# One power per head for both norms, a second value half one score later, and a new TensorE order in linear attention

### What is the reference?

```python
def _L2_attn_b_ref(x, wq, wk, wv, wo, q_norm_w, k_norm_w, rope_cos, rope_sin):   # 16 heads of 128
    q, k, v = (heads of x @ w.T)
    q, k = rmsnorm(q, q_norm_w), rmsnorm(k, k_norm_w)
    q, k = apply_rope(q, ...), apply_rope(k, ...)
    scores = 50 * tanh((q @ k^T) * scale / 50)           # causal mask, softmax, @ v, then @ wo.T

def _L1_attn_a_ref(hidden_states, Wq, Wk, Wog, Wig, Wo, g_norm_w):
    o = _gla_chunk(softmax(x @ Wq.T), sigmoid(x @ Wk.T), x, gf)     # chunks of 64 tokens, a state between them
    go = o @ Wog.T + x @ Wig.T
    on = o * lax.rsqrt(jnp.mean(o * o, axis=-1, keepdims=True) + EPS) * g_norm_w
    return (on * (go * jax.nn.sigmoid(go))) @ Wo.T
```

### What does the change do?

In the softcapped attention v1 and s8 change places in the list of steps, the two powers of 8 columns become one of 16 columns after t0, and their two semaphores one. In the linear attention the calls of TensorE, ScalarE and VectorE are put in another order; each does what it did.

```diff
-STEPS = "s0 s1 q0 s2 k0 o0 s3 q1 o1 s4 k1 o2 s5 o3 s6 m0 v0 s7 t0 v1 s8 s9 s10 b0 s11 b1 o4 o5 o6 o7".split()
+STEPS = "s0 s1 q0 s2 k0 o0 s3 q1 o1 s4 k1 o2 s5 o3 s6 m0 v0 s7 t0 s8 v1 s9 s10 b0 s11 b1 o4 o5 o6 o7".split()
...
-                def invert(h, e, of, done):
+                def invert(h, e):
                     pool.wait_ge(turned_kept, h + 1)
-                    nc.gpsimd.tensor_tensor(inverse[e][:, of], turned[:, of], power[:, of], ALU.pow).then_inc(done, 1)
+                    nc.gpsimd.tensor_tensor(inverse[e][:], turned[:], power[:], ALU.pow).then_inc(inverted, 1)
...
                             if kt >= 4 * half:
                                 mask(h, kt)
-                            if more and kt == 4:
-                                invert(h + 1, 1 - e, slice(NT, 2 * NT), k_inverted)
                         elif more and step[0] in "qk":
                             square(h + 1, 1 - e, step)
                         elif more and step[0] == "t":
-                            invert(h + 1, 1 - e, slice(0, NT), q_inverted)
+                            invert(h + 1, 1 - e)
...
                     if kind == "b":
-                        pe.wait_ge(q_inverted, h + 1)
+                        pe.wait_ge(inverted, h + 1)
...
             turn_output(0)
+            add_states(3)
             finish_gate(0)
             output(2)
-            add_states(3)
             turn_output(1)
+            output(3)
             finish_gate(1)
-            output(3)
             start_gate(2)
             turn_output(2)
+            start_gate(3)
             finish_gate(2)
+            turn_output(3)
             turn_gated(0)
+            finish_gate(3)
+            turn_gated(1)
             project(0)
-            turn_gated(1)
-            start_gate(3)
-            turn_output(3)
-            finish_gate(3)
+            turn_gated(2)
             project(1)
-            turn_gated(2)
+            turn_gated(3)
             project(2)
-            turn_gated(3)
             project(3)
...
             keep_turned(1)
+            keep_output(3)
+            square(2)
             gate(1)
-            square(2)
-            keep_output(3)
             keep_turned(2)
-            gate(2)
             square(3)
             keep_turned(3)
+            gate(2)
             gate(3)
...
             keep_gated(0)
+            multiply(2)
             keep_gated(1)
-            multiply(2)
+            multiply(3)
             add(0)
             keep_gated(2)
-            multiply(3)
             add(1)
             keep_gated(3)
```

More of the change, by code:

```diff
@@ L1463, in capped_attention @@
             made, kept, filled = st.sem("made"), st.sem("kept"), st.sem("filled")
-            squares_summed, meaned = st.sem("squares_summed"), st.sem("meaned")
-            q_inverted, k_inverted = st.sem("q_inverted"), st.sem("k_inverted")
+            squares_summed, meaned, inverted = st.sem("squares_summed"), st.sem("meaned"), st.sem("inverted")
             scored, capped, exped, masked = st.sem("scored"), st.sem("capped"), st.sem("exped"), st.sem("masked")
@@ L1654, in cap @@
                     if u == 0:
-                        act.wait_ge(k_inverted, h + 1)
+                        act.wait_ge(inverted, h + 1)
                     act.wait_ge(exped, h * NU + (u - 3 + 1 + THREE))
@@ L1693, in first_inverse @@
                     dve.wait_ge(rooted, 1)
-                    for of, done in ((slice(0, NT), q_inverted), (slice(NT, 2 * NT), k_inverted)):
-                        nc.vector.reciprocal(inverse[0][:, of], root[:, of]).then_inc(done, 1)
+                    nc.vector.reciprocal(inverse[0][:], root[:]).then_inc(inverted, 1)
                 def keep_made(h, e, step):
```

### What does the profiler show before the change?

How to read it: one execution, slowest core, us unless ns; L and a number is a source line. 1 busy time by engine, 2 the same in 40 slices (tenths; PEclk the granted TensorE clock), 3 DMA queues, 4 the chain that set the end, 5 groups by cost and what they waited for, 6 DMA issues and landing times. The chain is left out here.

```text
span 3091.0 us, 40246 instructions
## 1 busy us (share of the span) xinstructions
PE 2932.4 (95%) x14969; PEld 1777.3 (57%) x14969; DVE 1355.0 (44%) x3180; ACT 1152.3 (37%) x2113; POOL 580.6 (19%) x744
## 2 busy tenths in 40 slices
PE   7989999989999999999999999999999999999978
PEld 4453455644465555556666666656666667754545
DVE  6758425686134114211333333334333332258587
ACT  3645514546132112111433333323433333225476
POOL 2021001130012222222000000012333332130165
PEclk9999999999999999999999999999999999999989
DMA  2021000020102231332100000000000010121031
GB/s 96 19 62 49 25 24 27 10 75 2 50 12 85 84 94 56 87 93 84 38 16 11 11 11 28 1 32 11 16 11 16 11 38 13 38 43 42 12 100 59
DMA packets 70509, 122.98 MB, mean 40 GB/s; under 512 B 15918, under 2 KB 45968, under 8 KB 70048
## 3 DMA queue, kind: packets, MB, share of 16 engines
q1 hardware_dynamic: 68716, 119.09, 12.8%
q10 hardware_dynamic: 1600, 1.31, 0.2%
HBM read 93.26 MB, written 1.54 MB: 31 GB/s over the span
## 5 line engine op out<-in xcount | busy, mean ns | idle before, releaser
L222 POOL TENSOR_TENSOR scale<-scale,powers 128x1 f32<-128x1 f32 (+1 forms) x98 | 57.5, 586 | 1407.7 <-DVE scale L203 1407.7
L2454 DVE TENSOR_TENSOR L1f_inner<-psum,L1f_gate 128x512 f32<-128x512 f32 x96 | 66.3, 691 | 354.8 <-PE psum L2351 354.7
L1657 ACT ACTIVATE L2b_tanh<-psum,L2b_inverse 128x512 f32<-128x512 f32 x192 | 110.7, 580 | 291.5 <-PE psum L1605 291.5
L2435 ACT ACTIVATE L1f_gate<-psum 128x512 f32<-128x512 f32 x96 | 57.2, 597 | 392.0 <-PE psum L2329 386.0
L1232 ACT ACTIVATE L0f_weights<-psum 128x1024 f32<-128x1024 f32 (+1 forms) x192 | 148.9, 812 | 109.8 <-PE psum L1056 83.0
L2308 POOL TENSOR_TENSOR L1f_inner<-L1f_inner,L1f_weight 128x512 f32<-128x512 f32 x96 | 119.2, 1264 | 359.0 <-DMA L1f_weight<-combine 345.9
L1614 PEld LDWEIGHTS psum<-L2b_v,L2b_weights 128*128 128x128 f32 x1152 | 140.8, 191 | 59.3 <-POOL L2b_weights L1521 30.6
L1614 PE MATMUL psum<-L2b_v,L2b_weights 128*128 128x129 f32 x1152 | 147.6, 277 | 22.0 <-POOL L2b_weights L1521 21.9
L2095 ACT ACTIVATE L2a_probs<-psum,L2a_negmax 128x512 f32<-128x512 f32 (+7 forms) x128 | 95.0, 742 | 172.3 <-DVE L2a_negmax L2129 172.2
L1605 PE MATMUL psum<-L2b_q,L2b_k 128*128 128x512 f32 (+3 forms) x384 | 147.4, 487 | 1.0 <-DVE L2b_q L1724 0.8
L1982 PE MATMUL psum<-L2a_k,L2a_q 128*128 128x512 f32 (+3 forms) x384 | 145.1, 487 | 0.0
(11 more groups left out here) (536 smaller groups left out, 6129.7 us busy)
## 6 DMA issues: line engine op xcount, KB each, us to landing
L1f_w<-in_L1f_w SPq DMA_DIRECT2D x32, 384.0 KB, 3.7
L1f_weight<-combine SPq DMA_DIRECT2D x32, 384.0 KB, 4.4
L1f_weight<-combine SPq DMA_DIRECT2D x32, 256.0 KB, 4.6
scan_spread_b<-bc SPq DMA_DIRECT2D x16, 512.0 KB, 3.7
L0f_qs<-L0f_part SPq DMA_DIRECT2D x96, 64.0 KB, 2.6
experts_early<-in_L1f_w SPq DMA_DIRECT2D x16, 384.0 KB, 3.5
L2a_early<-in_L2a_w SPq DMA_DIRECT2D x16, 384.0 KB, 3.0
L2b_early<-in_L2b_w SPq DMA_DIRECT2D x16, 384.0 KB, 3.0
```

The costliest lines, as they stand in the source:

```text
L1657: nc.scalar.activation(tanhs[u % 3][:, at:], ps_scores[u % 3][:, at:], ACT.Tanh, scale=inverse[e][:, NT + kt:NT + kt + 1]).then_inc(capped, 1)
```

### How long did it take before?

| | us |
|---|---|
| median of 3 runs (lowest to highest) | 3091.82 (3091.37 to 3093.15) |
| the profiled execution | 3092.75, span 3091.0 |
| PE busy | 2932.4 (95% of the span) |
| DVE, ACT, POOL busy | 1355.0, 1152.3, 580.6 |
| L2b's heads, 2115 to 2605 | 490.0, PE busy 464.7, granted clock 1.00 |

### Faster or slower?

Faster: a run takes 1.1% less time than it did.

| | before | after |
|---|---|---|
| median of 4 runs, us | 3092.49 | 3060.80 |
| lowest to highest | 3091.37 to 3094.89 | 3057.11 to 3062.89 |
| the profiled execution / its span | 3092.75 / 3091.0 | 3057.11 / 3055.4 |
| PE busy | 2932.4 | 2915.5 |
| mean granted clock of the profiled execution | 0.988 | 0.992 |

The ratio is 0.9893 with a 95% interval of 0.9877 to 0.9908: 31.7 us faster by the medians, where 20.3 were forecast.

The account below looks back on a forecast made before the run. TensorE was taken to bound both stages, so only its waits could be won: 1.03 us over 15 heads, 15.5 us, plus 5 us in linear attention, 20.5 us in sum, gave 3071.5 us, range 3065 to 3080.

Parts of the forecast that it names:

- the second wait of each head: Softcapped attention, before o5: k's power between the masks of s8 and s9 causes it; removing it gains 0.63 us a head.
- The first wait: Softcapped attention, 0.64 us before o4, ending with the Exp of s8: s8 ahead of v1 gains about 0.4 us.
- The longer power: Softcapped attention, before b0: a power of sixteen columns takes about 2.9 us and just fits ahead of b0's weights load.
- Linear attention: TensorE's gaps at the first three gate products close, the fourth halves; the last projection starts about 5 us earlier.

### Why was the prediction right in its mechanisms and wrong in its sum?

The kernel became 31.7 us faster, 3092.49 to 3060.80, and 25.5 of them are waits of TensorE that closed: 20.2 us in the softcapped attention and 5.3 in the linear attention, measured between the first matmuls of the stages. The rest, about 6 us, is clock in stages that weren't edited. The forecast of 3071.5 us had 15.5, 5 and nothing, so two steps failed: the second wait of each head was priced by its idle time, and the clock of the other stages was taken to stay as it was, with no reason given.

**The second wait of each head: right cause, mis-sized.** A head ends with four outputs, o4 to o7, 52 matmuls of TensorE, and each of them needs one more of the scores s8 to s11, masked by GpSimd. The prediction said that the power for k, 1.64 us on GpSimd between the masks of s8 and s9, holds o5, and that taking it away is worth the 0.63 us that TensorE sat idle. With the two powers made one, and nothing else changed, the wait was gone and the stage of the softcapped attention went from 491.69 to 478.32 us, 13.4 us or 0.89 a head. The step that failed is the reading of the idle time as the cost of the wait. In the kernel before:

```profile
2300.62 1.38 PE L1614 MATMUL psum<-L2b_v,L2b_weights 128*128 128x129 f32 x10 [0.64 <-POOL L2b_weights L1521]
2302.63 4.96 PE L1614 MATMUL psum<-L2b_v,L2b_weights 128*128 128x129 f32 x42 [0.63 <-POOL L2b_weights L1521]
```

From the start of o4 to the start of o5 the kernel before took 2.01 us (2300.62 to 2302.63), and o4's ten matmuls take 1.14 by the pace of the run with one power alone, where all 52 of o4 to o7 took 5.91 us (2266.41 to 2272.32). The wait cost 0.87 us. Idle time counts from the modelled end of the last matmul, here 1.38 us after the first began, and in an unbroken row the next one has started by then. The weights load's idle time, 0.82 us at the same place, was nearer. The Trainium skill, "TensorE: Matmul & The Clock Gate", section "Step-by-step: what each phase is for", says that the drain of one matmul overlaps the fill of the next. This case agrees in kind: matmuls listed at 0.27 us each follow one another every 0.11, and this wait cost 0.24 us more than the idle time shown. How much of the 0.24 is the drain was not measured.

**The first wait: right, nearly to size.** The prediction said that score s8 ahead of the value half v1 ends ScalarE's idle 1.88 us, but that the Exp of s8, which o4 needs, still stands behind the Tanh of s9, so that only about 0.4 us come of it. With one power, v1 ahead of s8 and s8 ahead of v1 differ by 478.32 - 471.54 us, 0.45 a head; o4 still waits 0.19 us where it had waited 0.64. Here the idle times do give the size, as a wait is left on both sides. Both together are 1.34 us a head, 30.54 to 29.20 us, in each of 15 heads, where 1.03 had been forecast: 4.7 us of the sum's error of 11.

**The longer power: right.** A line through powers of two and eight columns gave 2.9 us for sixteen, ready just before b0, the broadcast that reads it. It took 2.90 us and ended 0.16 us ahead of b0's weights load. A power longer by more than that would have begun to hold b0; it wasn't tried.

**Linear attention: right.** Forecast 5 us, measured 5.33 (65.64 to 60.31). The first three gate products wait no more, the fourth 0.24 us of its 0.68, and the last transpose of gated rows waits 0.69 us for VectorE, where 1 had been forecast.

**What the prediction did not have: the clock behind the edit.** It took every unedited stage at its old length. In the trace after, the experts behind linear attention took 254.93 us for 258.21, the second experts 254.94 for 256.55, the wide attention 566.19 for 567.88 and the decay scan 24.60 for 23.77: 5.8 us less together, as their time at half clock (granted clock 0.5, 1.2 GHz for 2.4) went from 20.4 to 6.8 us. This is tied to the place in time. With linear attention's new order alone the kernel gained 17.0 us, and its mean clock was 0.991 to 0.993 in all four executions; with the same order and 5.4 us of dummy matmuls ahead of it, so that what follows starts where it had been (940.6 us), all of these stages had their old lengths again, the clock was 0.988 to 0.989 in ten executions, and nothing was gained (3093.27 us against 3092.01 of before, both on a second chip). Filling TensorE's gaps in the old order with dummy matmuls, at the same length of the stage, changed nothing (3092.24 us). So the denser TensorE was not what spared the stretches; the earlier start of the rest was, by a means that no run shows.

By the Trainium skill, "TensorE: Matmul & The Clock Gate", section "What's actually happening", the monitor that sets the clock runs freely and doesn't restart with a kernel, so that the moment of a change depends on where the work falls. That alone would let the stretches vary between executions, and in part they do: the first attention, the same code in all eight traces, had 10.2, 13.7 or 17.1 us at half clock. The one in the experts varied little: in the five traces that have it, it began 2.5 to 2.9 us behind their first matmul, which stood anywhere from 938.4 to 940.7 us.

**What stays open.** The first attention stage, ahead of both edits, took 359.25 us (17.1 at half clock) in one trace of before and 355.82 (10.2) after, but also 355.87 with the softcapped edit alone and 359.16 with the power alone. These 3.4 us of the profiled difference belong to no edit that was isolated. All three traces of the new order without padding had this shorter first attention, so their experts start 8 to 9 us earlier and not 5.3; whether 5.3 alone would do is shown by no trace. Nor was it tried which other shifts would spare or bring stretches. In the first set of runs the kernel before took 3095.72 us, 3 to 4 more than in the two other comparisons, so the 17.0 us of linear attention alone may hold some of that; the new order with and without padding was not measured on the same chip.

### What carries over to other kernels?

Size a short wait of TensorE by start to start against the same matmuls in an unbroken row, not by the matmul's idle time: here 0.87 us against 0.63, times 15. The weights load's idle time, 0.82, came nearer in this one case. A small operation off the bottleneck engine is dear when it stands between two that the bottleneck waits for one after another; put it where that engine has slack, and work out from two sizes whether it still fits. And when a kernel is shortened early on, expect the granted clock of later, untouched stages to come out otherwise: compare stage by stage before giving the whole difference to the edit, and allow some us for it in the range.

### What did the runs show of the hardware?

The half-clock stretches behind the edit were not set off by how busy TensorE was in the stage ahead: PE busy 30.07, 33.69 or 33.84 of 35 us (900 to 935 us, the kernel before, its gaps filled with dummy matmuls, and the new order behind 5.4 us of them) was followed by the same 6.8 us at half clock, from 942 to 944 us on, while the new order alone, with 33.52, had none. Starting the experts at 932.5 instead of 940.7 us was enough to spare three such stretches, the last of them 1,080 us later; starting them at 938.4 (the softcapped attention changed alone) was not. The stretch set in while TensorE ran 32 matmuls of 32 columns, which took 4.49 us with it and 3.73 without, and it had idled no more than 0.42 us before them.

A power on GpSimd costs by the column on 128 partitions: 0.71 us for 2, 1.64 for 8 and 2.90 for 16, so one of 16 saves 0.38 us against two of 8.
